# Mamba and experts on one core: the step-size product over 128 rows, the norm of batch r+2 one step earlier, and experts' ranks from one comparison per pair

## The chip, the cores and the metric

The kernel runs on one core of one Trainium2 chip. The metric is device time in microseconds (us), as the median of several executions. A profile of one execution stands beside it; its clock starts at the first instruction of the program.

## What is computed

A two-layer network over x of 8 batches of 512 tokens of 256 channels. Layer 0 mixes tokens, adds a Mamba block and then a mixture of experts with a shared expert; layer 1 adds an attention and a modulated feed-forward network. Only layer 0 is touched. Cut to what matters:

```python
u = jax.nn.silu(conv)
x_dbl = jnp.einsum('bld,de->ble', u, W_xproj)          # 16 step-size rows, 16 of B, 16 of C
delta = jax.nn.softplus(jnp.einsum('blr,rd->bld', dt_lr, W_dt) + b_dt)
h = dA_t * h + dBu_t                                    # scan over 512 tokens, 16 states a channel
y_t = jnp.einsum('bdn,bn->bd', h, C_t)
...
masked = jnp.where(smask, scores, 0.0)                  # 16 experts, two of four groups kept
topk_idx = jax.lax.top_k(masked, TOP_K)[1]              # the first index wins a tie
combine = jnp.zeros((T, E)).at[jnp.arange(T)[:, None], topk_idx].add(topk_w)
```

## The kernel before

**Layout.** Channels lie on the 128 partitions and the 512 tokens of a batch on the free axis. The Mamba block has 512 channels, so four tiles of 128 x 512, handled as two halves of two tiles. Each engine's program is written out by hand as one sequence, with counting semaphores between the engines.

**Rounds and steps.** `mamba_and_experts` runs 8 rounds r, one a batch, of 32 steps k. A step is one state n = k mod 16 of one half: POOL multiplies du by the broadcast row B into h (L371), ACT writes exp(delta * A) for both tiles into PSUM (`decay`, L403), DVE scans each tile (L962), POOL multiplies h by the broadcast row C (L377), and the products are summed into PSUM, by PE with the identity in steps 0 to 15 (`sum_states` on PE) and by DVE in steps 16 to 31 (L971). POOL's order is input part of step k+1, then output part of step k. h has four buffers, so POOL's input part of step k waits until the sum of step k-4 is done.

**What rides along.** In the same steps of round r the engines also do, in a fixed order within each step: `prep(r+1, k)` (input projection, convolution, gates, step sizes of the next batch: PE steps 0 to 9 and 13, DVE's `step_size`, L920, in steps 12 to 14); `norm(r+2, k)` (layer norm of the batch after: mean, centring, squares, variance, root, reciprocal, scaling, in steps 14 to 16); `route(r-1, k)` (norm, gate and expert choice of the batch before, steps 3 to 17); and from step 15 on the 20 experts of batch r-1, of which four are parts of the shared expert: PE up product, ACT tanh (L545), DVE `expert_act` (L991) and `expert_weigh` (L998), PE down product. Expert j's up product waits for `expert_act` of expert j-1. In round 0 the preparation is three steps late (`FIRST_SHIFT`), batch 1's norm runs in the first steps, and PE also mixes the tokens of batches 2 to 7 in between. After round 7 the routing and experts of batch 7 run alone; attention and the feed-forward network follow.

**The norm.** PE multiplies by 1/256 in bank 6 (mean), DVE subtracts it (L882), ACT squares into `m_act` (L427), PE sums the squares of 128 tokens each into bank 7 with 16 products of one column, ACT takes the root (L430, with a table load of its own), DVE the reciprocal (L885), PE spreads it in bank 6, DVE scales (L888). Banks 6 and 7 before that hold step-size products, so the mean waits for `delta2`.

**The step-size product.** Rows 32 to 48 of `xd` (16 step-size rows and a row of ones) times rows 32 to 48 of `w_dt` (with the bias as last row): 17 rows of contraction, ten instructions of 128 x 512 a batch, five products of two instructions each.

**The ranks.** For each of four groups of 128 tokens DVE makes two 16 x 16 comparisons (greater, L1061; equal, L1062), masks the equal ones to lower indices (L1063), adds (L1064) and reduces to a rank (L1065). Each waits for the one before through a semaphore. Two groups run in step 12, two in step 13; step 15 turns ranks to weights (L1067 to L1072) and step 16 to three bf16 parts.

Almost every PE instruction has line L589, the helper `mm`; tiles tell them apart. On DVE the comparison tiles show as route_region (SBUF) and ps (PSUM).

Of the kernel before, what the change touches and what calls it, by code (L numbers as in the profile page):

```python
# [96 lines left out]
def mamba_and_experts(nc, ctx, a, hT, ident, means, eps, ps, x_in, qkv_w, o_w, proj_loaded):  # L97
# [25 lines left out]
    lower = sb("lower", [P, E, E])  # L123

# [6 lines left out]
    xd = sb("xd", [XD + 1, S])  # L131
# [28 lines left out]
    c_gt = view(0, E * E)  # L160
# [8 lines left out]
    c_eq = ps[:, 5, 0:E * E]  # L169
# [18 lines left out]
                         + ["tap", "tapb", "cap", "aneg", "identb", "pick_expert", "pad"])  # L188
# [4 lines left out]
    half_copied = sem("half_copied")  # L193
# [12 lines left out]
    def conv_names(c):  # L206
# [19 lines left out]
                         + [f"{n}{t}" for t in range(4) for n in ("cgt", "ceq", "ceql", "csum", "cr")]  # L226
# [33 lines left out]
    with nc.Block() as block:  # L260
        @block.sync
        def _(sp):
# [24 lines left out]
            load_x(0, 1)  # L287
            for dst, src in (
                (w_in[:], a["w_in"].rearrange("(c p) o -> p c o", p=P)),
                (w_x[:], a["w_x"].rearrange("(c p) o -> p c o", p=P)),  # L290
                (xd[XD:XD + 1, :], a["ones"]), (w_dt[2 * NS:XD + 1, :], a["w_dt"]),
            ):
                sp.dma_start(dst, src).then_inc(loaded, 16)
# [63 lines left out]
        def _(pool):  # L357

            pool.wait_ge(tok_tensor.sem, tok_tensor.at(0, "hi"))
# [30 lines left out]
        def _(act):  # L390
# [33 lines left out]
            def norm(n, k):  # L424
                if k == 14:
                    act.wait_ge(norm_vector.sem, norm_vector.at(n, "xc"))
                    A.activation(m_act[:], xc[:], ACT.Square).then_inc(norm_scalar.sem, 1)  # L427
                if k == 15:
                    act.wait_ge(norm_tensor.sem, norm_tensor.at(n, "var"))
                    A.activation(inv[:, 0, :], ps[:, 7, 0:4], ACT.Sqrt, bias=eps[:, 0:1]).then_inc(norm_scalar.sem, 1)  # L430
# [126 lines left out]
            for r in range(B):  # L557
                for k in range(KSTEP):
                    if k + 1 < KSTEP:
                        decay(r, k + 1)  # L560
                    elif r + 1 < B:
                        decay(r + 1, 0)
                    if r:
                        route(r - 1, k)
                    late = 0 if r else FIRST_SHIFT
                    if r == 0:
                        keep_first_round(k)
                    if r == 0 and k < 3:
# [18 lines left out]
        def _(pe):  # L587
# [71 lines left out]
            def prep(n, k):  # L659
# [19 lines left out]
                def step(c, bank):  # L679
                    mm(ps[:, bank, :], w_dt[2 * NS:XD + 1, c * P:(c + 1) * P], xd[2 * NS:XD + 1, :], True, True).then_inc(prep_tensor.sem, 1)  # L680
# [157 lines left out]
            for r in range(B):  # L838
# [3 lines left out]
                for k in range(KSTEP + 1):  # L842
                    if r == 0 and k < 3:
                        norm(1, 14 + k)
# [31 lines left out]
        def _(dve):  # L876
            V = nc.vector

            def norm(n, k):
                if k == 14:  # L880
# [124 lines left out]
            def route(m, k):  # L1005
# [48 lines left out]
                for t in range(4):  # L1054
                    if k == (12, 12, 13, 13)[t]:
                        if t == 0:
                            dve.wait_ge(route_vector.sem, route_vector.at(m, "mp"))
                        own = masked[:, t * E:(t + 1) * E].rearrange("p (i o) -> p i o", o=1).to_broadcast([P, E, E])
                        other = masked_ps[:, t * E:(t + 1) * E].rearrange("p (o j) -> p o j", o=1).to_broadcast([P, E, E])
                        cg, ce = (v.rearrange("p (i j) -> p i j", i=E) for v in (c_gt, c_eq))  # L1060
# [33 lines left out]
            V.tensor_copy(pick_expert[:], picks_f[:]).then_inc(setup_vector.sem, 1)  # L1094
            V.memset(comb_p[:], 0.0).then_inc(setup_vector.sem, 1)
# [5 lines left out]
            for r in range(B):  # L1101
                for k in range(KSTEP):
# [20 lines left out]
                    if r == 0 and k < 3:  # L1123
                        norm(1, 14 + k)
# [27 lines left out]
            for j, k in enumerate((12, 13, 15, 16)):  # L1152
                route(B - 1, k)
# [832 lines left out]
```

## Time and profile before

| | us |
|---|---|
| median of 3 runs (2398.45 to 2405.87) | 2402.73 |
| the profiled execution | 2391.55 |
| its span, first to last instruction | 2389.7 |
| PE busy | 2105.4 (88%) |
| DVE busy | 1697.0 (71%) |
| POOL busy | 1241.2 (52%) |
| ACT busy | 789.3 (33%) |
| scan instructions on DVE, L962, 512 of 1.209 | 608.5 |
| POOL input parts L371 and output parts L377, 256 each | 604.3 and 609.0 |

The eight rounds lie between about 77 and 1483 us of the span. The last part, attention and the feed-forward network from about 1560 us on, has no POOL work to speak of. Busy time of PE counts modelled ends of pipelined products. Idle time in brackets in a timeline row is that of the engine just before the row, with what ended it.

### The profile page before, as it was taken

To read this page: it belongs to the slowest core of one execution; us is meant where nothing else is said; L and a number is where in the kernel's file an instruction comes from. 1 tells how busy PE (TensorE), PEld (TensorE's weight loads), DVE (VectorE), ACT (ScalarE), POOL (GpSimd) and SP (SyncE) were. 2 spreads that over 40 slices of the span, in tenths; PEclk is the share of its full clock that TensorE was granted. 3 is DMA by queue.
4 is the path that set the end of the run, shared out by engine and by line. 5 is a ranking of instruction groups with operands and counts; after the bars stand their busy time and mean duration, and the time that the engine had idled before them with its cause. 6 is when DMAs were issued, how large, how long until landed. Compare 5 with 4: busy or idle time off the path is not lost. (4 is left out here: it accounts for less than half of the span.)

```text
span 2389.7 us, 17021 instructions
## 1 busy us (share of the span) xinstructions
PE 2105.4 (88%) x5116; PEld 913.3 (38%) x5116; DVE 1697.0 (71%) x2056; ACT 789.3 (33%) x1163; POOL 1241.2 (52%) x544
## 2 busy tenths in 40 slices
PE   8989778978978978978978778889999997989998
PEld 3434333433433433433423323434444443434443
DVE  3567879979979979979979789443489997641000
ACT  2553444443444443444434333114300001302111
POOL 0698878878878878878888887000000003200000
PEclk9999889989989989989989889899999998999999
DMA  6445333323323323323333332010000004494221
GB/s 223 138 140 196 118 89 97 97 85 97 101 89 97 98 84 98 100 89 97 98 95 98 98 101 75 1 45 0 0 0 0 0 0 165 133 363 161 88 89 60
DMA packets 105299, 227.46 MB, mean 95 GB/s; under 512 B 14386, under 2 KB 25450, under 8 KB 99332
## 3 DMA queue, kind: packets, MB, share of 16 engines
q1 hardware_dynamic: 100372, 200.30, 26.7%
q10 hardware_dynamic: 2304, 16.78, 1.7%
q0 software_dynamic: 2544, 9.44, 1.0%
q8 instruction: 36, 0.59, 0.1%
q14 instruction: 43, 0.35, 0.0%
HBM read 201.83 MB, written 24.64 MB: 95 GB/s over the span
## 5 line engine op out<-in xcount | busy, mean ns | idle before, releaser
L377 POOL TENSOR_TENSOR h<-h,c_row 128x1024 f32<-128x1024 f32 x256 | 609.0, 2379 | 184.3 <-DVE h L962 183.9
L962 DVE TENSOR_TENSOR_SCAN h<-ps,h 128x512 f32<-128x512 f32 x512 | 608.5, 1209 | 74.9 <-POOL h L371 60.6
L371 POOL TENSOR_TENSOR h<-du,b_row 128x1024 f32<-128x1024 f32 x256 | 604.3, 2361 | 80.6 <-DVE du L955 49.6
L403 ACT ACTIVATE ps<-delta,a_neg 128x512 f32<-128x512 f32 x512 | 350.0, 690 | 527.9 <-DVE h L962 526.4
L589 PE MATMUL ps<-h,ident 128*128 128x512 f32 x512 | 279.8, 681 | 40.9 <-POOL h L377 39.5
L589 PE MATMUL ps<-mx,up_w 128*128 128x512 f32 x512 | 248.5, 608 | 51.7 <-DVE m_act L991 51.7
L1686 POOL MEMSET base_f<- 128x128 f32 x1 | 0.2, 204 | 519.0 <-POOLq L1223 519.0
L589 PE MATMUL ps<-m_act,down_w 128*128 128x512 f32 x512 | 242.4, 596 | 2.9 <-DVE m_act L998 2.9
L1705 POOL DMA_DIRECT2D out_dram<-x_in x8 | 5.7, 717 | 324.9 <-DVE x_in L1912 324.9
L589 PEld LDWEIGHTS ps<-h,ident 128*128 128x128 f32 x512 | 101.8, 210 | 189.7 <-issue 119.8
L589 PEld LDWEIGHTS ps<-mx,up_w 128*128 128x128 f32 x512 | 90.5, 189 | 201.2 <-DVE m_act L991 131.9
L1912 DVE SCALAR_TENSOR_TENSOR x_in<-ps,mb,hT 128x512 f32<-128x512 f32 x16 | 11.3, 745 | 211.9 <-PE ps L1712 211.9
L991 DVE SCALAR_TENSOR_TENSOR m_act<-m_act,ps 128x512 f32<-128x512 f32 x160 | 107.0, 669 | 70.5 <-ACT m_act L545 70.3
L545 ACT ACTIVATE m_act<-ps 128x512 f32<-128x512 f32 x160 | 95.4, 597 | 175.5 <-PE ps L589 175.5
L971 DVE TENSOR_TENSOR ps<-ps,h 128x1024 f32<-128x1024 f32 x120 | 147.1, 1226 | 0.0
L589 PEld LDWEIGHTS ps<-m_act,down_w 128*128 128x128 f32 x512 | 97.2, 191 | 87.6 <-issue 75.4
L1243 PE MATMUL ps<-prod,heads 128*128 128x512 f32 x256 | 121.6, 606 | 9.0 <-DVE prod L1468 8.2
L589 PE MATMUL ps<-xc,w_in 128*128 128x512 f32 x256 | 122.6, 610 | 5.1 <-DVE m_act L991 3.7
L1243 PE MATMUL ps<-w_row,unheads 128*128 128x512 f32 x256 | 120.2, 595 | 3.7 <-DVE part L1495 3.6
L1712 PE MATMUL ps<-xn_f,tw 128*128 128x512 f32 x256 | 113.0, 600 | 2.4 <-DVE mixed L1905 2.4
L1712 PE MATMUL ps<-tw 128*128 128x512 f32 x256 | 111.2, 592 | 0.0
L589 PE MATMUL ps<-mx,sup_w 128*128 128x512 f32 x128 | 75.4, 720 | 30.8 <-DVE m_act L991 29.0
(205 smaller groups left out, 2739.8 us busy)
## 6 DMA issues: line engine op xcount, KB each, us to landing
b_row<-bc_dram SPq DMA_DIRECT2D x256, 256.0 KB, 3.2
c_row<-bc_dram SPq DMA_DIRECT2D x256, 256.0 KB, 3.2
tw<-in_tw_dram SPq DMA_DIRECT2D x16, 1024.0 KB, 13.0
own_w<-mixed ACTq DMA_DIRECT2D x16, 1024.0 KB, 8.6
tw<-own_w SPq DMA_DIRECT2D x16, 1024.0 KB, 7.3
x_in<-in_x_dram SPq DMA_DIRECT2D x8, 1024.0 KB, 5.1
mx<-in_x_dram SPq DMA_DIRECT2D x8, 512.0 KB, 4.7
route_region<-in_x_dram SPq DMA_DIRECT2D x8, 512.0 KB, 6.1
```

The source lines that it names most:

```text
L371: nc.gpsimd.tensor_tensor(h[:, k % TILES], du[:, 2 * half:2 * half + 2, :], spread_over(b_row[:, k % 2, :], 2), ALU.mult)\
L377: nc.gpsimd.tensor_tensor(h[:, k % TILES], h[:, k % TILES], spread_over(c_row[:, k % 2, :], 2), ALU.mult)\
L403: A.activation(ps[:, 2 + i, :], delta[:, r % 2, c, :], ACT.Exp, scale=a_neg[:, c, n:n + 1]).then_inc(scan_scalar.sem, 1)
L545: A.activation(m_act[:, j % 2, :], ps[:, 4, :], ACT.Tanh, scale=0.5).then_inc(expert_scalar.sem, 1)
L589: return nc.tensor.matmul(o, w, x, start=first, stop=last)
L962: V.tensor_tensor_scan(v, ps[:, 2 + i, :], v, 0.0, ALU.mult, ALU.add).then_inc(scan_vector.sem, 1)
L971: V.tensor_tensor(ps[:, 0:2, :], ps[:, 0:2, :], h[:, k % TILES], ALU.add).then_inc(sum_vector.sem, 1)
L991: V.scalar_tensor_tensor(m_act[:, j % 2, :], m_act[:, j % 2, :], 1.0, ps[:, 4, :], ALU.add, ALU.mult)\
L1243: return nc.tensor.matmul(o, w, x, start=first, stop=last)
L1705: pool.dma_start(out[:, :, b * S:(b + 1) * S].rearrange("c p s -> p c s"), res[:, b % 2]).then_inc(stored[b % 2], 16)
L1712: return nc.tensor.matmul(o, w, x, start=first, stop=last)
L1912: last = V.scalar_tensor_tensor(res[:, b % 2, c, :], ps[:, 4 + 2 * (b % 2) + c, :], mb[:, FC + c, b:b + 1], hT[:, c, tok_cols(b)], ALU.add ...
```

## The change

The step-size product contracts over all 128 rows: `xd` grows to 128 rows, and POOL sets it and `w_dt` to zero at the start; SP's load of the ones row and of `w_dt` waits for that and goes ahead of `w_in` and `w_x`. The norm's mean, centring and squares go from step 14 to 13, variance and root from 15 to 14; the reciprocal stays in 15 and the scaling in 16. In round 0 batch 1's norm takes four steps rather than three. The ranks use one comparison: ge(i, j) = "j at least i" for j before i, reduced over j for rank and over i for the count of those that pass; the rank is the first minus the second plus the number of later experts, the constant `after`.

```diff
-    xd = sb("xd", [XD + 1, S])
+    xd = sb("xd", [P, S])
...
             load_x(0, 1)
+            sp.wait_ge(padded, 2)
+            sp.dma_start(xd[XD:XD + 1, :], a["ones"]).then_inc(loaded, 16)
+            sp.dma_start(w_dt[2 * NS:XD + 1, :], a["w_dt"]).then_inc(loaded, 16)
             for dst, src in (
                 (w_in[:], a["w_in"].rearrange("(c p) o -> p c o", p=P)),
                 (w_x[:], a["w_x"].rearrange("(c p) o -> p c o", p=P)),
-                (xd[XD:XD + 1, :], a["ones"]), (w_dt[2 * NS:XD + 1, :], a["w_dt"]),
             ):
...
+            nc.gpsimd.memset(xd[:], 0.0).then_inc(padded, 1)
+            nc.gpsimd.memset(w_dt[:], 0.0).then_inc(padded, 1)
...
             def norm(n, k):                                             # ACT
-                if k == 14:
+                if k == 13:
                     act.wait_ge(norm_vector.sem, norm_vector.at(n, "xc"))
                     A.activation(m_act[:], xc[:], ACT.Square).then_inc(norm_scalar.sem, 1)
-                if k == 15:
+                if k == 14:
                     act.wait_ge(norm_tensor.sem, norm_tensor.at(n, "var"))
...
             def norm(n, k):                                             # PE
-                if k == 14:
+                if k == 13:
                     pe.wait_ge(tok_scalar.sem, tok_scalar.at(n, "h"))
                     if n:
-                        pe.wait_ge(prep_vector.sem, prep_vector.at(n - 1, "delta2"))
+                        pe.wait_ge(prep_vector.sem, prep_vector.at(n - 1, "delta2" if n == 1 else "delta1"))
...
-                if k == 15:
+                if k == 14:
                     pe.wait_ge(norm_scalar.sem, norm_scalar.at(n, "sq"))
+                    if n >= 2:
+                        pe.wait_ge(prep_vector.sem, prep_vector.at(n - 1, "delta2"))
...
-                    mm(ps[:, bank, :], w_dt[2 * NS:XD + 1, c * P:(c + 1) * P], xd[2 * NS:XD + 1, :], True, True).then_inc(prep_tensor.sem, 1)
+                    mm(ps[:, bank, :], w_dt[:, c * P:(c + 1) * P], xd[:], True, True).then_inc(prep_tensor.sem, 1)
...
-                    if r == 0 and k < 3:
-                        norm(1, 14 + k)
+                    if r == 0 and k < 4:
+                        norm(1, 13 + k)
...
             def norm(n, k):                                             # DVE
-                if k == 14:
+                if k == 13:
                     dve.wait_ge(norm_tensor.sem, norm_tensor.at(n, "mean"))
...
-                for t in range(4):
-                    if k == (12, 12, 13, 13)[t]:
...
-                        V.tensor_tensor(cg, other, own, ALU.is_gt).then_inc(route_vector.sem, 1)
-                        step(V.tensor_tensor(ce, other, own, ALU.is_equal), f"ceq{t}")
-                        step(V.tensor_tensor(ce, ce, lower[:], ALU.mult), f"ceql{t}")
-                        step(V.tensor_tensor(c_gt, c_gt, c_eq, ALU.add), f"csum{t}")
-                        step(V.tensor_reduce(rank[:, t * E:(t + 1) * E], cg, AX.X, ALU.add), f"cr{t}")
+                if k in (12, 13):
...
+                    for t in range(2):
...
+                        step(V.tensor_tensor(c_ge, other, own, ALU.is_ge), f"cge{g}{t}")
+                        step(V.tensor_tensor(c_ahead[:, t], c_ge, lower[:], ALU.mult), f"cah{g}{t}")
+                    V.tensor_reduce(rank[:, two], c_ahead.rearrange("p t i j -> p (t i) j"), AX.X, ALU.add).then_inc(route_vector.sem, 1)
+                    step(V.tensor_reduce(passed_ps[:, two], c_ahead.rearrange("p t i j -> p t j i"), AX.X, ALU.add), f"cps{g}")
+                if k == 14:
+                    step(V.tensor_tensor(passed_ps.rearrange("p (t e) -> p t e", t=4), passed_ps.rearrange("p (t e) -> p t e", t=4),
+                                         after[:].rearrange("p (t e) -> p t e", t=1).to_broadcast([P, 4, E]), ALU.subtract), "cnet")
+                    V.tensor_tensor(rank, rank, passed_ps, ALU.subtract).then_inc(route_vector.sem, 1)
                 if k == 15:
+                    dve.wait_ge(route_vector.sem, route_vector.at(m, "rank"))
...
+            V.tensor_reduce(after[:], lower[:].rearrange("p i j -> p j i"), AX.X, ALU.add).then_inc(setup_vector.sem, 1)
...
             for j, k in enumerate((12, 13, 15, 16)):
+                if k == 15:
+                    route(B - 1, 14)
                 route(B - 1, k)
```

## Rows read from the trace of the kernel before

**Rows 1.** Page, part 2: busy tenths of two engines in 40 slices.
```profile
DVE  3567879979979979979979789443489997641000
POOL 0698878878878878878888887000000003200000
```

**Rows 2.** View of waits: engine and line, what ended them; total, times, longest.
```profile
DVE inv L885 <- ACT inv L430: 27.9, 8, 6.4
```

**Rows 3.** Timeline of DVE, round 1, steps 12 to 16: start, duration, instruction, idle before.
```profile
312.27 2.34 DVE L962 TENSOR_TENSOR_SCAN h<-ps,h 128x512 f32<-128x512 f32 x2 [0.87 <-POOL h L371]
...
315.71 0.41 DVE L1061 TENSOR_TENSOR route_region<-ps,route_region 128x256 f32<-128x256 f32 x1
...
320.05 2.34 DVE L962 TENSOR_TENSOR_SCAN h<-ps,h 128x512 f32<-128x512 f32 x2
...
327.22 2.34 DVE L962 TENSOR_TENSOR_SCAN h<-ps,h 128x512 f32<-128x512 f32 x2
...
330.06 1.21 DVE L882 TENSOR_TENSOR xc<-hT,ps 128x1024 f32<-128x1024 f32 x1
...
336.32 0.18 DVE L885 RECIPROCAL inv<-inv 128x4 f32<-128x4 f32 x1 [2.80 <-ACT inv L430]
...
337.85 1.22 DVE L962 TENSOR_TENSOR_SCAN h<-ps,h 128x512 f32<-128x512 f32 x1
340.01 0.69 DVE L991 SCALAR_TENSOR_TENSOR m_act<-m_act,ps 128x512 f32<-128x512 f32 x1 [0.93 <-ACT m_act L545]
...
345.42 1.41 DVE L978 SCALAR_TENSOR_TENSOR ps<-u,d_skip,ps 128x512 f32<-128x512 f32 x2 [1.03 <-PE ps L589]
```

**Rows 4.** Timeline of POOL, round 1: the output part of step 17.
```profile
351.02 2.36 POOL L377 TENSOR_TENSOR h<-h,c_row 128x1024 f32<-128x1024 f32 x1 [4.43 <-DVE h L962]
```

**Rows 5.** Timeline of PE, round 1, steps 15 and 16.
```profile
332.41 3.57 PE L589 MATMUL ps<-means,m_act 128*128 128x1 f32 x16 [5.56 <-ACT m_act L427]
335.85 3.50 PE L589 MATMUL ps<-mx,sup_w 128*128 128x512 f32 x4
...
343.51 1.88 PE L589 MATMUL ps<-h,ident 128*128 128x512 f32 x4
```

**Rows 6.** Timeline of ACT, round 1, around the norm.
```profile
329.59 0.69 ACT L403 ACTIVATE ps<-delta,a_neg 128x512 f32<-128x512 f32 x1 [0.42 <-DVE h L962]
331.30 1.06 ACT L427 ACTIVATE m_act<-xc 128x1024 f32<-128x1024 f32 x1 [1.02 <-DVE xc L882]
...
334.26 1.28 ACT L430 ACT_TABLE_LOAD   x1
```

**Rows 7.** Lines of DVE by form: shapes, count, busy us, mean ns, idle before.
```profile
L1065 DVE TENSOR_REDUCE route_region<-route_region 128x16 f32<-128x256 f32 x32 | 13.4, 420 | 1.1
L1484 DVE TENSOR_REDUCE total<-s_tok 128x64 f32<-128x512 f32 x8 | 8.0, 1005 | 0.0
L1048 DVE TENSOR_TENSOR route_region<-route_region,ps 128x64 f32<-128x64 f32 x8 | 1.8, 221 | 0.3
```

**Rows 8.** Timeline of DVE, round 6, which has no norm: start of step 16.
```profile
1232.40 1.22 DVE L962 TENSOR_TENSOR_SCAN h<-ps,h 128x512 f32<-128x512 f32 x1 [0.68 <-POOL h L371]
```

**Rows 9.** Windows: steps 9 to 11 of rounds 3 and 4: engines' busy us, PEclk, DMA share, GB/s.
```profile
655.54:670.71 15.17, 14.37 (x30) 5.09 (x29) 10.44 (x27) 9.83 (x15) 13.91 (x7) 0.89 0.36 102
832.92:851.87 18.95, 18.95 (x27) 6.57 (x27) 10.43 (x27) 10.77 (x16) 13.98 (x7) 0.55 0.24 83
```

**Rows 10.** Timeline of PE, round 2, steps 9 to 11; PE never idles from first to last.
```profile
477.77 2.07 PE L589 MATMUL ps<-xd,w_dt 17*128 17x512 f32 x2
...
483.48 3.78 PE L589 MATMUL ps<-xd,w_dt 17*128 17x512 f32 x4
487.18 8.06 PE L589 MATMUL ps<-h,ident 128*128 128x512 f32 x12
```

**Rows 11.** Timelines of round 0, step 18 and 19: PE and DVE.
```profile
170.40 8.83 PE L589 MATMUL ps<-x_in,tok_w 128*128 128x512 f32 x16 [3.87 <-DVE delta L920]
...
188.81 1.22 DVE L888 TENSOR_TENSOR xc<-xc,ps 128x1024 f32<-128x1024 f32 x1 [2.89 <-PE ps L589]
```

More of the change, by code:

```diff
@@ L123, in mamba_and_experts @@
     lower = sb("lower", [P, E, E])
+    after = sb("after", [P, E])
     u = sb("u", [P, 2, DC, S])
@@ L158, in x_chunk @@
         return x_in[:, c, :] if c < HALF else mx[:, c - HALF, :] if c < HALF + HC else sq[:, c - HALF - HC, :]
-    c_gt = view(0, E * E)
+    c_ahead = view(0, 2 * E * E).rearrange("p (t i j) -> p t i j", t=2, i=E)
     pairs = view(1024, 6, 4 * NG)
@@ L167, in mamba_and_experts @@
     wsum = view(1344, 4)
-    c_eq = ps[:, 5, 0:E * E]
+    c_ge = ps[:, 5, 0:E * E].rearrange("p (i j) -> p i j", i=E)
+    passed_ps = ps[:, 5, 256:256 + 4 * E]
     grank_ps = ps[:, 5, 464:464 + 4 * NG]
@@ L187, in mamba_and_experts @@
     setup_vector = Steps(sem("setup_vector"), ["warm"] + [f"tok{k}" for k in range(XC)]
-                         + ["tap", "tapb", "cap", "aneg", "identb", "pick_expert", "pad"])
+                         + ["tap", "tapb", "cap", "aneg", "identb", "pick_expert", "after", "pad"])
     setup_scalar = Steps(sem("setup_scalar"), ["aexp"])
@@ L192, in mamba_and_experts @@
     tok_scalar = Steps(sem("tok_scalar"), ["h"])
-    half_copied = sem("half_copied")
+    half_copied, padded = sem("half_copied"), sem("padded")
     norm_tensor = Steps(sem("norm_tensor"), ["mean", "var", "inv"])
@@ L225, in mamba_and_experts @@
                                                "ggt", "geq", "geql", "gsumr", "gr", "gm", "msk", "mp"]
-                         + [f"{n}{t}" for t in range(4) for n in ("cgt", "ceq", "ceql", "csum", "cr")]
+                         + [n.format(g=g) for g in range(2) for n in ("cge{g}0", "cah{g}0", "cge{g}1", "cah{g}1", "cr{g}", "cps{g}")] + ["cnet", "rank"]
                          + ["sp2", "w", "ws", "wr", "rcp", "comb", "k1", "q1", "k2", "q2", "k3"])
@@ L842, in _ @@
                 for k in range(KSTEP + 1):
-                    if r == 0 and k < 3:
-                        norm(1, 14 + k)
+                    if r == 0 and k < 4:
+                        norm(1, 13 + k)
                     if r == 0:
@@ L1053, in route @@
                     V.tensor_copy(masked_ps, masked).then_inc(route_vector.sem, 1)
-                for t in range(4):
-                    if k == (12, 12, 13, 13)[t]:
[L1056 to L1060, printed above, removed]
-                        V.tensor_tensor(cg, other, own, ALU.is_gt).then_inc(route_vector.sem, 1)
-                        step(V.tensor_tensor(ce, other, own, ALU.is_equal), f"ceq{t}")
-                        step(V.tensor_tensor(ce, ce, lower[:], ALU.mult), f"ceql{t}")
-                        step(V.tensor_tensor(c_gt, c_gt, c_eq, ALU.add), f"csum{t}")
-                        step(V.tensor_reduce(rank[:, t * E:(t + 1) * E], cg, AX.X, ALU.add), f"cr{t}")
+                if k in (12, 13):
+                    g = k - 12
+                    if g == 0:
+                        dve.wait_ge(route_vector.sem, route_vector.at(m, "mp"))
+                    two = slice(2 * g * E, 2 * g * E + 2 * E)
+                    for t in range(2):
+                        at = slice((2 * g + t) * E, (2 * g + t + 1) * E)
+                        own = masked[:, at].rearrange("p (i o) -> p i o", o=1).to_broadcast([P, E, E])
+                        other = masked_ps[:, at].rearrange("p (o j) -> p o j", o=1).to_broadcast([P, E, E])
+                        step(V.tensor_tensor(c_ge, other, own, ALU.is_ge), f"cge{g}{t}")
+                        step(V.tensor_tensor(c_ahead[:, t], c_ge, lower[:], ALU.mult), f"cah{g}{t}")
+                    V.tensor_reduce(rank[:, two], c_ahead.rearrange("p t i j -> p (t i) j"), AX.X, ALU.add).then_inc(route_vector.sem, 1)
+                    step(V.tensor_reduce(passed_ps[:, two], c_ahead.rearrange("p t i j -> p t j i"), AX.X, ALU.add), f"cps{g}")
@@ L1122, in _ @@
                     late = 0 if r else FIRST_SHIFT
-                    if r == 0 and k < 3:
-                        norm(1, 14 + k)
+                    if r == 0 and k < 4:
+                        norm(1, 13 + k)
                     if r + 1 < B:
```

## The prediction

> **What bounds the kernel now.** I read the slices of the page first: in the eight rounds DVE and POOL are both nearly full, by turns [rows 1]. DVE's timeline then says who is late. POOL's two multiplications of 2.36 [rows 4] make a step of 4.7 us; DVE has two scans, 2.3 us, and whatever rides along. From step 12 on that is more: step 12 of round 1 runs from 312.27 to 320.05, 7.78 us, and 4.34 of them (315.71 to 320.05) are the ranks of two groups [rows 3]. By step 17 POOL stands idle for 4.43 us until a scan of DVE ends [rows 4]. So from step 12 to the end of a round DVE's sequence is the path; steps 5 to 11 go at POOL's pace. Within DVE's steps 12 to 16 three waits lie on the path: 2.80 for the root before the reciprocal, 0.93 for the first expert's tanh, 1.03 for PE's sum of step 15 [rows 3]. The view of waits has 27.9 us for the reciprocal in 8 norms [rows 2]; five of these, in rounds 1 to 5, look like this one, two lie in round 0 and one ahead of the rounds. The windows show a second place: steps 9 to 11 take 15.17 us in round 3 and 18.95 in round 4, with DVE and POOL equally busy and a granted clock of 0.89 against 0.55 [rows 9]; rounds 2 and 6 are as round 4, round 5 as round 3.
>
> **Ranks.** Before, two groups take ten instructions, 4.34 us, 0.434 each [rows 3]. After, they take four of that kind, 1.74; a contiguous reduction of 512 elements; and a transposed one of 512 elements that reads every 16th element in turn. The first: 0.42 for 256 elements [rows 7], so at most 0.84, and about 0.69 if 0.15 of it doesn't grow with length (64 elements take 0.22 [rows 7]); nothing waits for it at once, so 0.61 of the sequence. The second has its like in attention's sum over keys, also 512 elements of SBUF in steps of 16: 1.005 [rows 7], and 0.04 to the next. Sum 1.74 + 0.61 + 1.05 = 3.40, at most 3.6: I take 0.84 saved (0.7 to 0.95), twice a round. Step 14 gains two operations of 64 elements, 0.22 each [rows 7], 0.40 with their overlap. The new reduction in the setup, about 0.6 by the same rows, falls into DVE's wait for the first mean, and SP's new wait ends with two memsets that POOL has ahead of any other work; both cost nothing, or up to 1 us if that cover failed.
>
> **The norm in rounds 1 to 5.** The centring (1.21 at 330.06 [rows 3]) leaves step 14 for step 13, which changes nothing in DVE's sum. The wait of 2.80 should go: between centring and reciprocal there are now a step's ranks, a step size, the 0.40 and two pairs of scans, some 9 us, against 5.05 before (331.27 to 336.32), which the squares (1.06), their sums (3.57) and the root fill [rows 3, 5, 6]. So step 16 starts 2 x 0.84 - 0.40 + 2.80 = 4.08 earlier, at 333.77 on round 1's clock. What is late next?
> POOL: the scans of step 14 end at 329.56 now [rows 3] and 0.5 earlier after (0.84 twice, less 1.2 of centring); output part 14 and input part 16, 4.7 us, then end at 333.8, the same moment. A still shorter DVE would gain nothing here.
> ACT: behind those scans stand a decay (0.69), the root's table load (1.28), the root, the load back and the decay of step 16 [rows 6], together about 4.2: 333.3, so 0.5 to spare.
> PE: step 13 starts at 319.2; scans 2.3, a step size 0.5 (329.56 to 330.06), centring 1.2, squares 1.06 end at 324.4; the sums at the slow rate of now 3.57, 328.0; then the sum of step 13 and the first up product, each 1.88 at full clock and 3.50 at half [rows 3, 5, 6], so 331.8 to 335.0, and a tanh of some 0.6. DVE wants it at 335.0. So the 0.93 goes, and since expert 1's up product and PE's sum behind it start from there, the 1.03 too: 6.0 a round.
> PE's clock is the open cost. It was low through the sums of squares and the first up product, after 5.56 idle [rows 5]; the idle time shrinks, the one-column products stay. A slow stretch as long as now, about 7 us, costs 2.1 where it hurts most. I take 5.7, by the spare time above, with 3.9 to 6.0 as bounds: 28.5 for five rounds (19.5 to 30).
>
> **What moves with it.** PE now waits for the squares in step 14; queued behind is the sum of step 13, whose buffer POOL wants for step 17. ACT waits for the sums in step 14, and the decay of step 16 is queued behind that; both are in the working above. The mean waits for `delta1` in place of `delta2`, both from DVE ahead of the centring. No DMA moves but the two of the setup.
>
> **Rounds 6 and 7, tail.** No norm there, and in round 6 DVE waits 0.68 for POOL at step 16 [rows 8], which covers the 0.40. Each gains what the scans of step 14 gain, 1.7 (1.3 to 1.7): 3.4. In the routing of batch 7 the first expert's act stands behind the ranks of one step: 0.9.
>
> **Round 0.** There the long waits for the reciprocal came from token mixing on PE, and taking them away hardly helps, since mixing holds the scaling all the same: the mixing of batch 4 starts at 170.40, when the last step size is there, its two halves come before the spreading, and DVE waits 2.89 for that at 188.81 [rows 11]. The mean, a step earlier, now stands ahead of a sum that DVE wants, 1.88. In the first steps batch 1's scaling comes a step later, where POOL is the slower one. I take 1 gained (-1 to 3).
>
> **The full-row step size.** Four 17-row instructions take 3.78 at half clock [rows 10] and four of 128 rows 3.50 [rows 5], so rows alone add no time. What matters is the clock. 0.89 over 15.17 us is 3.3 us at 1.2 GHz, 0.55 over 18.95 is 17 [rows 9]. In round 2, one of the long ones, PE is never idle from 477.77 to 495, and all its products to 487 run at half rate, 17-row ones between those with the identity; it is back at 2.4 GHz within the run of twelve full-row products (8.06, where 3.50 a four would make 10.5 and 1.88 a four 5.6) [rows 5, 10]. So it stayed low while 17-row products kept coming and rose in a run without them. If full-row products bring it back in their place, rounds 2, 4 and 6 look like round 3: 18.95 - 15.17 = 3.8 each, 11 in all. Above: if steps 9 to 11 of six rounds fell to POOL's 13.9 [rows 9], 19. Below: rows don't matter, 0; or the new round length makes rounds 3 and 5 like round 4, -8. I take 11, by the rows of round 2.
> The Trainium skill (TensorE: Matmul & The Clock Gate, "What's actually happening") says that the gate is set by how busy the engine has lately been, slow being the state of an idle one. By that rule PE, which has no idle moment here, would gain nothing from more rows, and the sum would lack the 11. The trace speaks against it in so far as the clock stayed low on a PE that never idled [rows 10].
>
> **Sum.** 28.5 + 3.4 + 0.9 + 1 + 11 = 44.8. The profiled execution took 2391.55 and would take 2346.8; the median of the runs, 2402.73, is 11 above it, and I take the gain from the median: 2358.
>
> **Rivals.** (1) PE's clock doesn't heed rows: 33.8 gained, 2369. For it: the gate's 16-column products just ahead of the fall stay as they are. Against it: how it rose in round 2. It is also what the rule of the Trainium skill cited above would give. (2) The norm still holds DVE, since the sums of squares now stand among PE's sums of steps 12 and 13 and come late: 4.8 a round lost (2.80, 0.93, 1.03), 24, so 2382; against it are the 9 us of room. If besides the transposed reduction takes twice its 1.0 next to a busy POOL (two a round in seven rounds: 14) and the clock gives nothing, the gain is gone: 2407. (3) Slower: PE stays at 1.2 GHz from step 14 through 18. Then sum 13, up product 0, sum 14, up product 1 and sum 15 follow one another at 3.5 each from 328.0, the spreading between with 2: 347.5, later than 345.42 by 2.1, and three more products up to expert 3 add 1.6 each: 7 a round, 35; with 5 gained in the other rounds and none from the clock the time is 2433. It decides if the slow stretch there lasts about 20 us, where it is 7 now. (4) The change does less than it says: POOL (333.8 against 333.77 above) holds step 16 and the two short waits return: 4 a round, 2366.
>
> **Chances.** Forecast 0.55; rival 1, 0.25; rival 2, 0.08, of which 0.03 with all its parts; rival 3, 0.03; rival 4, 0.09. The forecast alone spans 2345 to 2368 by its bounds; the range takes in rivals 1 and 4, most of 2 and the larger clock gain: 2343 to 2381. About 0.3%, 7 us, is what a measurement of this kernel can tell from no change: faster 0.94, same 0.03 (rival 2 in full), slower 0.03 (rival 3).
>
> **What would show it.** On DVE in rounds 1 to 5: no idle time before the reciprocal, ranks of a step in 3.5 us, the transposed reduction near 1.0, and step 12 to the end of the first half in some 27.5 where it is 33.15 now (312.27 to 345.42). On PE: steps 9 to 11 near 15.2 us in all of rounds 2 to 6, with a clock near 0.9. On POOL: the 4.43 at step 17 near 2. The prediction is wrong if PE's products of steps 14 to 16 take 3.5 each throughout, if new waits for POOL or ACT stand before the scans of step 16, or if the long slow stretches persist.

## The result and the profile after

| | before | after |
|---|---|---|
| median, us | 2401.2 (2398.45 to 2405.87, 4 runs) | 2347.88 (2346.07 to 2352.76, 4 runs) |
| the profiled execution | 2391.55 | 2352.76 |
| its span | 2389.7 | 2350.9 |

The ratio is 0.978, 95% interval 0.976 to 0.980: 53 us by the medians, where 44.8 were forecast, and 39 between the two profiled executions. The profile of before is of one of its quickest executions and that of after of one of its slowest, so both numbers are needed below.

DVE's timeline of round 1 answers to [rows 3]. After, steps 12 to 16 are:

```profile
315.10 2.34 DVE L970 TENSOR_TENSOR_SCAN h<-ps,h 128x512 f32<-128x512 f32 x2 [0.87 <-POOL h L377]
...
318.54 0.42 DVE L1071 TENSOR_TENSOR ps<-ps,route_region 128x256 f32<-128x256 f32 x1
...
320.98 1.02 DVE L1074 TENSOR_REDUCE ps<-route_region 128x32 f32<-128x512 f32 x1
322.04 2.34 DVE L970 TENSOR_TENSOR_SCAN h<-ps,h 128x512 f32<-128x512 f32 x2
...
324.88 1.21 DVE L890 TENSOR_TENSOR xc<-hT,ps 128x1024 f32<-128x1024 f32 x1
...
332.34 0.22 DVE L1076 TENSOR_TENSOR ps<-ps,after 128x64 f32<-128x64 f32 x1
...
334.98 0.15 DVE L893 RECIPROCAL inv<-inv 128x4 f32<-128x4 f32 x1
...
336.66 1.22 DVE L970 TENSOR_TENSOR_SCAN h<-ps,h 128x512 f32<-128x512 f32 x1 [0.21 <-POOL h L377]
337.80 0.66 DVE L999 SCALAR_TENSOR_TENSOR m_act<-m_act,ps 128x512 f32<-128x512 f32 x1
...
342.26 1.41 DVE L986 SCALAR_TENSOR_TENSOR ps<-u,d_skip,ps 128x512 f32<-128x512 f32 x2 [0.36 <-PE ps L595]
```

The ranks of two groups take 318.54 to 322.04, 3.50 (before 4.34). The reciprocal at 334.98 and the first expert's product at 337.80 have no idle time ahead of them; the sum has 0.36 where it had 1.03. From the scans of step 12 to that sum it is 27.16 us where it was 33.15. In the view of waits the norm's line answers to [rows 2]:

```profile
DVE inv L893 <- ACT inv L436: 3.9, 2, 3.6
```

POOL's output parts of step 14 and, answering to [rows 4], of step 17:

```profile
331.92 2.35 POOL L383 TENSOR_TENSOR h<-h,c_row 128x1024 f32<-128x1024 f32 x1 [2.80 <-DVE h L970]
...
347.85 2.36 POOL L383 TENSOR_TENSOR h<-h,c_row 128x1024 f32<-128x1024 f32 x1 [2.04 <-DVE h L970]
```

And PE, round 1, steps 13 to 16, to [rows 5]:

```profile
320.90 1.07 PE L595 MATMUL ps<-xd,w_dt 128*128 128x512 f32 x2
...
327.23 3.07 PE L595 MATMUL ps<-means,m_act 128*128 128x1 f32 x16 [1.83 <-ACT m_act L433]
330.16 3.76 PE L595 MATMUL ps<-h,ident 128*128 128x512 f32 x4
333.71 2.35 PE L595 MATMUL ps<-mx,sup_w 128*128 128x512 f32 x4
335.90 1.88 PE L595 MATMUL ps<-h,ident 128*128 128x512 f32 x4
```

The output part of step 14 begins at 331.92, when a scan of DVE ends, and the input part of step 16 behind it holds the scan at 336.66 for 0.21 us. On PE the slow stretch is still there, but the up product ends at 336.1 and DVE comes for it at 337.80. The reductions have the forecast prices, by the lines of DVE (count, busy us, mean ns):

```profile
L1074 DVE TENSOR_REDUCE ps<-route_region 128x32 f32<-128x512 f32 x16 | 16.3, 1016 | 0.0
...
L1073 DVE TENSOR_REDUCE route_region<-route_region 128x32 f32<-128x512 f32 x16 | 11.0, 686 | 0.5
```

The scans' start times in DVE's timeline give each step's length, and with them the account between the two profiled executions (gains in us, in brackets the lengths before and after):

| place | forecast gain | measured |
|---|---|---|
| steps 12 to 16, rounds 1 to 5 (178.4 to 149.8 in all) | 28.5 | 28.6 |
| steps 12 to 16, rounds 6 and 7 | 3.4 | 3.4 |
| steps 7 to 11, rounds 2 to 6 (135.9 to 124.9) | 11 | 11.1 |
| round 0 (169.6 to 170.7) | 1 | -1.1 |
| all behind the rounds (906.6 to 910.4) | 0.9 | -3.8 |
| round 1 ahead of step 12 | 0 | -2.3 |
| round 7, steps 7 to 11 (26.5 to 24.1) | 0 | 2.4 |
| start of round 0 (77.3 to 76.7) | 0 | 0.6 |
| sum | 44.8 | 38.9 |

The experts of batch 7 end 0.3 us sooner after the last round, so the loss behind the rounds isn't in them, and where it comes from is open. Second profiles of both kernels, taken below, repeat it, with 906.7 for before and 910.1 for after, but the norm alone and the ranks alone spend 909.9 and 910.0 there, and the kernel after with 17 rows 906.7.

Some lines of the account belong to the two executions rather than to the change. By the second profiles round 0 gains 2.2, rounds 6 and 7 gain 0.0 and 3.4 in steps 12 to 16 in place of 1.7 each, and round 7 loses 2.4 in steps 7 to 11. Steps 12 to 16 of rounds 1 to 5 gain 27.2 there.

The third line holds the forecast number, but not the forecast picture. Windows of steps 7 to 11 (length, busy us of PE, PEld, DVE, ACT, POOL, then the granted clock, DMA share and GB/s), rounds 2 and 3 of before, then rounds 2 and 3 of after:

```profile
464.75:493.43 28.68, 28.68 (x64) 11.59 (x63) 18.66 (x34) 15.39 (x24) 23.71 (x11) 0.70 0.27 92
645.79:670.71 24.92, 24.12 (x67) 10.10 (x65) 18.67 (x35) 14.46 (x23) 23.66 (x11) 0.93 0.36 104
```

```profile
461.58:486.54 24.96, 22.94 (x71) 10.62 (x69) 20.48 (x34) 13.35 (x22) 22.73 (x11) 1.00 0.40 103
633.03:658.01 24.98, 22.97 (x71) 10.65 (x69) 20.48 (x34) 13.32 (x22) 22.72 (x11) 1.00 0.34 104
```

Before, the clock falls behind the gate's 16-column products (`gate_w`, the scores of the experts) in each of rounds 1 to 6, to 1.2 GHz for 17.07 us in rounds 2, 4 and 6, and for 6.83 or 3.41 in the others. PE, round 2 of before, the variance products of the route's norm and then the gate:

```profile
458.40 1.95 PE L589 MATMUL ps<-means,route_region 128*128 128x1 f32 x16 [1.18 <-ACT route_region L528]
460.21 1.96 PE L589 MATMUL ps<-h,ident 128*128 128x512 f32 x4
...
472.96 1.96 PE L589 MATMUL ps<-gate_w,mx 128*128 128x16 f32 x16
474.77 3.07 PE L589 MATMUL ps<-h,ident 128*128 128x512 f32 x4
```

After, the clock never falls there in rounds 1 to 6. It falls a little earlier, for 3.41 us in rounds 2 to 6 and for 6.83 in round 1, behind the route's one-column variance products; PE, round 2 of after:

```profile
455.22 1.95 PE L595 MATMUL ps<-means,route_region 128*128 128x1 f32 x16 [1.18 <-ACT route_region L534]
457.03 3.29 PE L595 MATMUL ps<-h,ident 128*128 128x512 f32 x4
460.25 3.96 PE L595 MATMUL ps<-u,w_x 128*48 128x512 f32 x8
...
471.14 1.85 PE L595 MATMUL ps<-gate_w,mx 128*128 128x16 f32 x16
472.85 1.96 PE L595 MATMUL ps<-h,ident 128*128 128x512 f32 x4
```

So the identity's products behind the variance take 3.29 where they took 1.96, and those behind the gate 1.96 where they took 3.07. Steps 9 to 11 take 12.05 us at a clock of 1.00 in rounds 2 to 6, not the 15.2 at 0.9 that the prediction named as its sign, and steps 7 and 8 take 12.9 where they took 9.8.

### The profile page after: what moved, and what is told of

It reads as the page before. It is cut to its first block and busy times, and to the rows that moved or that the text cites. A ratio compares the mean times of both kernels' runs of the same rounds, so it can differ in the third digit from the quotient of the medians.

```text
span 2350.9 us, 16954 instructions
## 1 busy us (share of the span) xinstructions
PE 2082.3 (89%) x5088; PEld 917.5 (39%) x5116; DVE 1693.6 (72%) x2009; ACT 787.4 (33%) x1163; POOL 1238.1 (53%) x546
## 3 DMA queue, kind: packets, MB, share of 16 engines
q1 hardware_dynamic: 100372, 200.30, 28.6%
## 5 line engine op out<-in xcount | busy, mean ns | idle before, releaser
L970 DVE TENSOR_TENSOR_SCAN h<-ps,h 128x512 f32<-128x512 f32 x512 | 608.5, 1209 | 49.2 <-POOL h L377 44.8
L595 PE MATMUL ps<-h,ident 128*128 128x512 f32 x512 | 270.9, 661 | 50.9 <-POOL h L383 49.1
L1885 ACT ACTIVATE tw<-ps,mb 128x512 f32<-128x512 f32 x64 | 43.9, 687 | 159.8 <-PE ps L1729 159.8
```

Of the source, the lines that this page charges most:

```text
L595: return nc.tensor.matmul(o, w, x, start=first, stop=last)
L970: V.tensor_tensor_scan(v, ps[:, 2 + i, :], v, 0.0, ALU.mult, ALU.add).then_inc(scan_vector.sem, 1)
L1885: nc.scalar.activation(hid[:, f, :], ps[:, f % 4, :], ACT.Gelu_apprx_tanh, bias=mb[:, f, b:b + 1]).then_inc(ffn_scalar.sem, 1)
```

## The experiments

Theory A is that of the prediction: full rows keep the clock up, the norm's wait and the ranks are worth what their rows say. The first rival is that the clock doesn't heed rows. Twelve runs follow. The first four and the next four shared their runs of before (medians 2400.35 and 2398.41), the last four had 2401.09. A ratio is to before, with its 95% interval.

**1. Each part alone, and all without the rows.** The step-size product alone:

```diff
...
-                    mm(ps[:, bank, :], w_dt[2 * NS:XD + 1, c * P:(c + 1) * P], xd[2 * NS:XD + 1, :], True, True).then_inc(prep_tensor.sem, 1)
+                    mm(ps[:, bank, :], w_dt[:, c * P:(c + 1) * P], xd[:], True, True).then_inc(prep_tensor.sem, 1)
```

> The kernel before with the step-size product over all 128 rows, nothing else changed. Theory A (rows hold the clock): while only full-row products follow, PE's clock comes back to 2.4 GHz after one short slow stretch, so steps 9 to 11 take about 15.2 us in every round from 2 to 6 and no slow stretch of 17 us is left; 11 us gained against an execution with three long stretches (rounds 2, 4, 6), up to 22 against one that has them in all six rounds: ratio 0.990 to 0.996. Rival (phase): whether the clock falls depends on where a round stands when the gate's narrow products run, rows don't matter; then under 3 us gained, ratio 0.999 to 1.001, and some rounds keep a slow stretch of 17 us.

2383.73 (2380.34 to 2387.64, 6 runs), ratio 0.9934 (0.9917 to 0.9952), inside theory A's range, but its sign did not come: steps 9 to 11 take 13.9 us in rounds 2 and 3 and 12.0 to 12.1 in rounds 4 to 6, not 15.2. The norm alone:

```diff
...
-                if k == 14:
+                if k == 13:
                     dve.wait_ge(norm_tensor.sem, norm_tensor.at(n, "mean"))
...
```

> The kernel before with the norm's mean, centring and squares in step 13 and its sums and root in step 14 (four steps for batch 1 in round 0), nothing else changed. Theory: no idle time before the reciprocal in rounds 1 to 5, steps 12 to 16 shorter by 2.8 for the root, 0.9 for the tanh and 0 to 1.0 for PE's sum: 3.7 to 4.7 a round, 18 to 24 us in all, ratio about 0.991. If POOL or PE take the wait over, under 2 a round, ratio above 0.996. Long slow stretches of PE's clock in steps 9 to 11 may come in other rounds than before, which is worth 3.7 us a round either way.

2368.13 (2367.68 to 2372.71, 4 runs), ratio 0.9876 (0.9854 to 0.9898). The ranks alone:

```diff
...
-                        step(V.tensor_tensor(ce, other, own, ALU.is_equal), f"ceq{t}")
...
+                        step(V.tensor_tensor(c_ge, other, own, ALU.is_ge), f"cge{g}{t}")
...
```

> The kernel before with ranks from one comparison per pair, nothing else changed. Theory: 0.84 less in step 12 and in step 13, and the 0.40 of step 14 is on the path or falls into the wait for the root, so 1.3 to 1.7 a round in seven rounds and about 0.9 in the last routing: 10 to 13 us, ratio 0.995. If the transposed reduction were slowed by POOL's work, it would take 2 us in place of 1.0 and the gain would be gone.

2382.74 (2376.99 to 2387.48, 6 runs), ratio 0.9931 (0.9911 to 0.995). The kernel after, with 17 rows:

```diff
-                    mm(ps[:, bank, :], w_dt[:, c * P:(c + 1) * P], xd[:], True, True).then_inc(prep_tensor.sem, 1)
+                    mm(ps[:, bank, :], w_dt[2 * NS:XD + 1, c * P:(c + 1) * P], xd[2 * NS:XD + 1, :], True, True).then_inc(prep_tensor.sem, 1)
```

> The changed kernel with the step-size product over 17 rows again, norm and ranks as changed. Theory A (rows hold the clock): PE's clock stays at 1.2 GHz for longer wherever a slow stretch meets the 17-row products; long stretches come back in some or all of rounds 1 to 6, time 2355 to 2370, ratio 0.981 to 0.987. Rival (phase): the new round length alone took the long stretches away; time as the changed kernel's, 2346 to 2352, ratio 0.977 to 0.980, and no slow stretch of 17 us in the profile.

2356.39 (2353.95 to 2360.46, 5 runs), ratio 0.9824 (0.9805 to 0.9843). The time lies in theory A's range, but the stretches of 17 us that it named did not come back: none in steps 5 to 11 of rounds 1 to 6 is longer than 6.83. Windows of steps 12 to 16, round 2, with the norm alone and with the ranks alone, where before has 35.62:

```profile
485.61:517.04 31.43, 24.50 (x66) 12.34 (x66) 29.56 (x52) 14.85 (x19) 26.82 (x12) 0.84 0.32 98
```

```profile
491.96:526.75 34.79, 26.27 (x71) 12.59 (x69) 28.79 (x47) 14.10 (x19) 27.84 (x12) 0.85 0.30 98
```

So in that round the norm alone is worth 4.2, the ranks alone 0.8, and both together 5.9. Over rounds 1 to 5 it is 20.0, 4.8 and 28.6, and the kernel after with 17 rows keeps 28.5 of it, so this part doesn't need the rows. But by the medians the single gains (rows, norm, ranks) are 16.6, 32.2 and 17.6 us, 66 in all, where together they give 53: each alone also takes most of the clock's loss in steps 7 to 11. In rounds 1 to 6 these steps take 161.3 us before, and 152.3 with the rows alone, 150.0 with the norm alone, 152.1 with the ranks alone, 153.4 in the kernel after with 17 rows. Norm and ranks don't touch PE's work of these steps. So most of the 11 us does not need the rows. Each of these edits gives the rounds another length; that this is what counts is argued, not shown. Where the clock falls differs too: behind the gate in two of six rounds with the norm alone, in four with the ranks alone and in two in the kernel after with 17 rows; behind the variance products in three, none and four. Rows alone show best what rows do: no fall behind the gate in 6 of 6 rounds. But in four of those the clock falls behind the variance products instead.

**2. The same two kernels profiled again.** No edit.

> The kernel before, unchanged, profiled once more. Its first profile has three slow stretches of 17.07 us in steps 8 to 11 (rounds 2, 4, 6) and 2391.55 us. If the length of these stretches is a matter of where the clock happens to stand when a round begins, another execution has another count of them, or other rounds, and its time follows at 3.7 to 5 us for each: with six of them 2399 to 2403. If the stretches belong to the kernel's sequence, the same three rounds show them again and the profiled time is 2391 to 2392.

One execution, 2392.7, and again three stretches of about 17.07 us, but in rounds 1, 3 and 5. The windows of steps 7 to 11 of rounds 2 and 3:

```profile
470.13:495.07 24.94, 24.12 (x67) 10.12 (x65) 18.67 (x36) 14.48 (x23) 23.68 (x11) 0.93 0.34 103
647.51:676.22 28.71, 28.71 (x64) 11.59 (x63) 18.67 (x35) 15.40 (x24) 23.73 (x11) 0.70 0.28 92
```

Long and short rounds take turns, and which come first differs between the two executions. So the long stretch is not bound to what a certain round computes. That executions of before near 2403 have more than three of them is only argued: six would add 11 us, but neither profile shows it.

> The kernel after, unchanged, beside the others of this call: 2346 to 2353, ratio 0.976 to 0.980. If 128 rows keep the clock from falling behind the gate's 16-column products, none of rounds 1 to 6 has a fall there, and a fall behind the route's one-column products, if there is one, costs steps 7 to 11 at most 3 us over 23.7.

2349.6 (2343.28 to 2352.98, 5 runs), ratio 0.9786 (0.9764 to 0.9807). No fall behind the gate; one behind the variance products in rounds 2 to 6, none in round 1, where steps 7 to 11 take 23.68.

**3. Filling PE's idle time ahead of the variance products.**

```diff
...
                 if k == 5:
+                    pe.wait_ge(route_vector.sem, route_vector.at(m, "xc"))
+                    for _ in range(2):
+                        mm(ps[:, 5, :], means[:], hT[:, 0, tok_cols(m)], True, True)
                     pe.wait_ge(route_scalar.sem, route_scalar.at(m, "sq"))
...
```

> The kernel after, with two spare full-row products of 512 columns into the route's own bank, put into PE's 1.18 us of idle time ahead of the 16 one-column variance products of the route; the spare results are overwritten and enter nothing. Theory A (the fall of the clock in steps 6 and 7 comes of that idle time together with the one-column products): the fall goes, steps 7 to 11 take 23.7 instead of 24.96 in rounds 2 to 6 and 26.64 in round 1, 8 to 10 us less than the kernel after, some 2339, ratio 0.973 to 0.976. Rival (the fall comes at this place whatever PE does just before): the slow stretches stay and the time is that of the kernel after within 3 us; should the products delay the variance instead, it is up to 3 us longer.

2345.09 (2344.14 to 2346.28, 5 runs), ratio 0.9781 (0.9763 to 0.98). PE, round 2:

```profile
452.31 1.98 PE L595 MATMUL ps<-hT,means 128*128 128x512 f32 x4
454.12 1.84 PE L595 MATMUL ps<-means,route_region 128*128 128x1 f32 x16
455.83 1.96 PE L595 MATMUL ps<-h,ident 128*128 128x512 f32 x4
```

The identity's products take 1.96 where they took 3.29, and no slow stretch is left in steps 5 to 11 of rounds 1 to 6. So the fall goes, as theory A of this run has it, but the time does not follow: 8 to 10 us were expected, and the median lies 4.5 below the 2349.6 of the kernel after, with intervals that overlap. Two spare products are four instructions, 1.98 us in all, where the idle time is 1.18, the variance comes 0.7 late, and steps 7 to 11 take 23.95. With one product in place of two:

> The kernel after with one spare product ahead of the route's variance products where the run before had two. There the two took 1.98 us in 1.18 of idle time, so the variance came 0.7 us late and steps 7 to 11 took 23.95. One should take 0.99. If it is enough to keep the clock up, the falls stay away in rounds 1 to 6 and steps 7 to 11 take 23.7: 1.5 us less in all than with two, 2343 to 2344. If the clock falls again in some rounds, these take 24.96 and the time is 2345 to 2350.

2341.62 (2336.41 to 2343.59, 5 runs), ratio 0.9744 (0.9729 to 0.9759), which is clear of the kernel after's (0.976 to 0.980). Again no fall behind the variance or the gate, and the windows of rounds 2 and 3 show POOL busy throughout:

```profile
459.82:483.50 23.68, 21.29 (x67) 10.20 (x65) 18.69 (x35) 14.38 (x23) 23.68 (x11) 1.00 0.36 110
630.27:653.94 23.67, 21.29 (x67) 10.20 (x65) 18.68 (x35) 14.39 (x23) 23.67 (x11) 1.00 0.36 110
```

The experts of batch 7, whose routing has the spare product too, run 2.9 us sooner after the last round (the same `expert_act` at 55.8 us behind it, in after at 58.7).

**4. Moving the first ranks into POOL's steps**, with two spare products and then with one; the two stages of the groups' choice go a step earlier with them:

```diff
...
-                if k in (12, 13):
-                    g = k - 12
+                if k in (11, 13):
+                    g = k // 13
...
```

> As the run with the spare products, and besides the first two groups' ranks go from step 12 to step 11, and the two stages of the groups' choice ahead of them from steps 10 and 11 to 9 and 10; the second two stay in step 13. In the first profiles' rounds without a slow stretch DVE waits 0.75, 1.52 and 0.86 us for POOL in steps 9 to 11. If POOL's pace bounds steps 5 to 11 and DVE's sequence what follows, 3.5 us of DVE's work move into 3.1 us of waiting: step 12 begins 0.4 later at most and steps 12 to 16 take 26.3 instead of 29.75, so 3 us a round, six rounds, 18 us below the run with the spare products: near 2321, ratio 0.966 to 0.969. If instead the wait of DVE is needed by POOL (its input parts come late once DVE's scans are late), nothing is gained: ratio as that run's.

2340.97 (2337.32 to 2345.51, 5 runs), ratio 0.9764 (0.9742 to 0.9785): 4 us, not 18. Steps 12 to 16 fall from 29.8 to between 26.3 and 26.9, but steps 7 to 11 rise from 23.95 to 26.55.

> One spare product, and the ranks of the first two groups in step 11 instead of 12. With two spare products this move gave 3.5 us in steps 12 to 16 and took 2.6 in steps 7 to 11, since there POOL was late by the same 1.9 us wait of DVE in step 7 and DVE had only 0.87 left to fill. Theory A: that wait came of the variance's delay; with one product DVE's waits of 0.75, 1.52 and 0.86 in steps 9 to 11 are there again to be filled, steps 7 to 11 take 24.2 and steps 12 to 16 26.3, 3.2 a round, six rounds: 2324 to 2328. Rival: the two scans a step and the choice of groups bound DVE there, no matter when POOL comes; then 26 and 26.9, and the time is that of the run with two, 2338 to 2342.

2331.35 (2322.33 to 2337.01, 5 runs), ratio 0.9697 (0.9679 to 0.9714). Windows of steps 7 to 11, then of steps 12 to 16, rounds 2 and 3:

```profile
455.43:480.21 24.78, 21.29 (x67) 10.20 (x65) 22.02 (x40) 15.56 (x24) 24.78 (x11) 1.00 0.32 107
625.22:650.01 24.79, 21.29 (x67) 10.20 (x65) 22.03 (x40) 15.56 (x24) 24.79 (x11) 1.00 0.34 106
```

```profile
480.21:508.12 27.91, 24.76 (x66) 11.32 (x66) 25.32 (x41) 13.67 (x18) 26.05 (x12) 0.82 0.36 111
650.01:676.35 26.34, 23.59 (x66) 11.36 (x66) 25.20 (x40) 13.67 (x18) 25.67 (x12) 0.87 0.37 115
```

DVE took 3.3 us more work into a stretch that grew by 1.1: theory A in direction, 24.8 for 24.2. It misses 3 to 7 us of the forecast time, part of it in rounds 2 and 4, where the clock (0.82) falls by step 12 and the mean comes 1.07 late. Filling the idle time ahead of the norm's variance products as well:

```diff
...
                 if k == 14:
-                    pe.wait_ge(norm_scalar.sem, norm_scalar.at(n, "sq"))
                     if n >= 2:
                         pe.wait_ge(prep_vector.sem, prep_vector.at(n - 1, "delta2"))
+                        for _ in range(2):
+                            mm(ps[:, 7, :], means[:], hT[:, 0, tok_cols(n)], True, True)
+                    pe.wait_ge(norm_scalar.sem, norm_scalar.at(n, "sq"))
...
```

> As the run of this call with one spare product and early ranks, and two spare products more (into bank 7, overwritten, entering nothing) in PE's idle time ahead of the one-column variance products of the norm, 3.18 us in round 2 of the kernel after. If the clock falls there by the same cause as in the route, the slow stretches of steps 14 to 16 go from rounds 0 to 5 too; in the kernel after they lie beside other work, so the time changes by less than 3 us (rounds of 30.8 in steps 12 to 16 become 29.75 in the kernel after; that is 1 us in one or two rounds). If the spare products instead hold back the variance, the 2.8 us wait ahead of the reciprocal returns in part, 1 to 2 us in each of five rounds, 5 to 10 longer.

2330.3 (2325.16 to 2330.55, 5 runs), ratio 0.9699 (0.9685 to 0.9713). In steps 12 to 16 the clock is 1.00 in four of rounds 1 to 5, and those steps take 132.9 us in all where they took 134.9, but the medians differ by 1.05 only, less than either run spreads. As expected, most of those stretches lay beside other work. This and the run before are the fastest kernels of the study, about 18 us below the change.

**5. Fewer rows than full**, in the kernel before:

```diff
...
-                    mm(ps[:, bank, :], w_dt[2 * NS:XD + 1, c * P:(c + 1) * P], xd[2 * NS:XD + 1, :], True, True).then_inc(prep_tensor.sem, 1)
+                    mm(ps[:, bank, :], w_dt[0:XD + 1, c * P:(c + 1) * P], xd[0:XD + 1, :], True, True).then_inc(prep_tensor.sem, 1)
```

> The kernel before with one change: the step-size product contracts over 49 rows (the 32 rows of B and C with weights of zero besides its 17). With 17 rows two profiles of the kernel before have a fall of the clock behind the gate's 16-column products in 12 of 12 rounds (rounds 1 to 6), with 128 rows alone its profile has one in none of 6. If it needs nearly full rows to keep the clock up, 49 leave it as with 17: six falls behind the gate, stretches of 17 us among them, and a ratio of 0.997 to 1.002. If it needs only more than a few rows, none of 6, and the ratio is that of 128 rows, 0.992 to 0.995. In between, falls that are shorter: 0.995 to 0.998.

2380.61 (2376.92 to 2403.08, 12 runs), ratio 0.9927 (0.9906 to 0.9947). The time is that of 128 rows alone, where shorter falls were expected to give 0.995 to 0.998. The trace is not that of 128 rows: the clock falls behind the gate in five of six rounds, for 3.41 or 6.83 us, never for 17. Two of its twelve executions took 2396 and 2403, as if they were the kernel before; they were not profiled. Steps 7 to 11 of rounds 1 to 6 take 149.1. So what costs there is mostly how long the clock stays down: a short fall costs 1.2 to 1.7 over the 23.7 of a clean round, a long one 5.0.

## Why the prediction was right or wrong

**The norm**, right in mechanism and place: 28.6 of 28.5 with the ranks, no idle time before the reciprocal, the next waits shrunk to 0.21 and 0.36. POOL, named as late next at 333.8 against 333.77, is what holds step 16, by 0.2; a new wait there was one of the prediction's signs of being wrong, and at this size it costs 1 us in five rounds. Round 3 kept a wait of 1.03 for PE's sum, the open cost of the clock. Rival 2 (the norm still holds DVE) and rival 3 (1.2 GHz through step 18) fall: 334.98 has no wait, and the products after 335.90 take 1.88. Rival 4 holds in small: 0.21 for POOL and 0.36 for the sum in place of 4 a round.

**The ranks**: 3.50 where 3.40 was taken, two reductions of 0.69 and 1.02 as estimated, 0.22 for each operation of step 14. Taken alone they give 1.7 in round 1, but only 0.7 to 0.9 in rounds 2 to 5. The wait for the root is 2.41 in all five of these, against 2.80 before, so it takes up no more than the 0.40. The rest lies behind it: the slow stretch there lasts 10.24 us in rounds 2 to 5 in place of 6.83, the first expert's wait grows to 1.20 and that of the scaling from 0.16 to between 0.61 and 0.77.

**Rounds 6 and 7**: 3.4 in both pairs of profiles, as forecast, though 1.7 each only in the first; in the second, round 6 gives nothing, its sum then waiting 3.14 for PE. **Round 0 and the tail** were not forecast well: round 0 lost 1.1 in one pair and gained 2.2 in the other, so its 1 is not settled, and batch 7's experts end 0.3 to 0.4 sooner in place of 0.9.

**The full-row step size** is the step that failed. It said that full rows bring the clock back, so that rounds 2, 4 and 6 look like round 3. The 11 us came, but they come as well with 17 rows (153.4 us with 17, 151.5 and 148.5 with 128, against 161.3). No round looks like round 3: its short fall behind the gate is gone too, and one behind the variance products has come, at about the same price, 24.96 against 24.92. That the forecast 11 and the measured 11.1 agree is luck in this: over rounds 1 to 6 the two pairs of profiles give 9.8 and 12.5. The trace of before could not tell "17 rows hold the clock down" from "the stretch is long in every second round", and I took one round's sequence as the cause. Rows do have a part: in rounds 1 to 6 of the five profiles with 17 rows the clock falls behind the gate in 20 of 30 (12 of 12 in the kernel before, 8 of 18 with norm, ranks or both changed), and in none of 48 in the eight with 128. By the medians 17 rows in place of 128 cost the kernel after 7 to 9 us (2356.39 against 2347.88 and 2349.6). How these divide between the clock and the rest is open, since the profiled executions differ by 3.5 only (2356.25 against 2352.76).

**The rule of the Trainium skill** (TensorE: Matmul & The Clock Gate, "What's actually happening") that was set against the rows, that the gate follows how busy the engine has lately been, agrees with the spare products: 1.18 us of idle time ahead of the one-column products, filled, and the fall is gone in 30 of 30 rounds of the five kernels that fill it, where after has it in 11 of 12. But the idle time alone does not bring the fall: the same 1.18 stands before the same products in the kernel before (458.40), and in its 12 rounds none follows. The fall behind the gate, which comes on a PE that has not idled since that wait and which the rows took away, isn't told by idle time.

**The total**, 2358 for 2347.88, inside the range. The gain of 44.8 was taken from the median of before; between the profiled executions it was 38.9, between the second two 39.7, and between medians 53. That the time came as near as 10 us is in part luck: the terms put at 1 us or nothing came out between 2.4 gained and 3.8 lost, most of them differ between executions, and no profile shows what the medians gain beyond 39.7. What failed here is to let one execution stand for the rest: executions of before spread over 2391.6 to 2406, of after over 2343 to 2353.

## What to carry to other kernels

Where a stretch repeats every round and is long in every second one, its cause is not in the round's work alone: profile the kernel again, or change the round's length by an unrelated edit, before naming a cause. When a wait is to be removed, list what each other engine would be ready at, as was done for step 16: the next limit came within 0.2 us. A short idle time of PE ahead of very narrow products can be worth filling with a spare product, if it fits into the idle time: one product of 1.12 us in 1.18 brought 6 to 8 us by the medians here, two of 1.98 in all brought 3 to 5.

## What was not expected of the hardware

The clock's fall moved. With the rows full it left the gate's products and came behind the variance products, some 15 us earlier, and there it went with one spare product of 1.12 us (two instructions). Why the rounds of before alternate, and why each of the edits stops that, was not settled.

DVE's product of two SBUF operands (du, 128x1024) takes 1.34 or between 2.8 and 3.0 in step 8 of rounds 1 to 6, by who starts first. One spare product, round 2, DVE and then POOL:

```profile
468.31 1.34 DVE L965 TENSOR_TENSOR du<-delta,u 128x1024 f32<-128x1024 f32 x1
```

```profile
468.54 3.33 POOL L383 TENSOR_TENSOR h<-h,c_row 128x1024 f32<-128x1024 f32 x1
```

The kernel after, round 2, DVE and then POOL:

```profile
466.79 0.69 DVE L921 SCALAR_TENSOR_TENSOR zg<-zg,ps 128x512 f32<-128x512 f32 x1 [2.91 <-ACT zg L458]
...
471.72 2.85 DVE L963 TENSOR_TENSOR du<-delta,u 128x1024 f32<-128x1024 f32 x1
```

```profile
471.13 2.36 POOL L383 TENSOR_TENSOR h<-h,c_row 128x1024 f32<-128x1024 f32 x1
```

Where DVE comes first POOL's part takes 3.33, 1.0 longer; where POOL comes first, DVE's takes 1.5 longer. So it seems that part of what a short fall of the clock costs is paid here: the 2.91 wait lets POOL get ahead. In round 7 of before the same product took 8.0 us while POOL ran part after part, in after 3.4, which lies behind the 2.4 us of the account. It is not the change's: in the second profiles it is 3.4 in before and 8.0 in after. The Trainium skill (SBUF — State Buffer, "SBUF: two separate sides") says that such a product and a GpSimd instruction reading SBUF lock each other out for a whole instruction; the two orders here agree.
